# Loading the weights of a layer in portions behind the four tiles of the layer before

**Profile.** One profiled execution on the slowest core, in us unless ns is written; L12 is line 12 of the kernel. 1 busy time (PEld: TensorE's weight loads), 2 busy tenths in 40 slices (PEclk: granted clock), 3 DMA queues, 4 the chain that ended last, 5 costly groups with the idle time before them and its releaser, 6 DMA issues.

```text
span 765.2 us, 24393 instructions; the slowest of 8 cores (750.2 to 765.2 us)
## 1 busy us (share of the span) xinstructions
PE 646.3 (84%) x10028; PEld 445.6 (58%) x10036; DVE 505.4 (66%) x1067; ACT 405.3 (53%) x727; POOL 415.9 (54%) x767
## 2 busy tenths in 40 slices
PE   6995789999889987999998998998668657898884
PEld 5773256666556665756666665666437514666663
DVE  4675477878757865787877786875246544766842
ACT  3672255656555745575756574656336113566552
POOL 3001677767756766586867776775036026556520
PEclk9898699999989998999999999999869657999997
DMA  8300511111522123302420341111030030000000
GB/s 144 96 2 20 161 44 38 47 42 45 156 55 51 44 49 128 80 16 70 162 66 23 91 149 37 46 37 44 2 110 1 0 91 1 1 2 1 2 2 14
DMA packets 29998, 41.53 MB, mean 54 GB/s; under 512 B 5656, under 2 KB 19008, under 8 KB 29120
## 3 DMA queue, kind: packets, MB, share of 16 engines
q1 hardware_dynamic: 29456, 39.91, 19.1%
q10 hardware_dynamic: 432, 0.07, 0.1%
HBM read 22.13 MB, written 0.26 MB: 29 GB/s over the span
## 4 chain that ended last, share of the span: by engine, by line
PE 62%; DVE 18%; issue 7%; ACT 6%; POOL 5%; DMA 0%; DVEq 0%; POOLq 0%; ACTq 0%
PE proj L1132 16%; PE sc L1132 11%; PE acc L1132 10%; PE turn L1132 7%; PE ops L1132 5%; PE turn L1266 4%; PE turn L1365 3%; DVE ssq L933 2%; PE turn L1314 2%; DVE rcs L939 2%; PE turn L1193 2%; DVE rcs L940 2%; DVE a_nmax L877 2%; PE acc L1136 2%; DVE fT L991 1%
## 5 line engine op out<-in xcount | busy, mean ns | idle before, releaser
L1132 PE MATMUL proj<-wqkv,hT 128*128 128x512 f32 x336 | 188.0, 653 | 14.5 <-DVE rcs L940 8.1
L561 POOL TENSOR_TENSOR rcs<-rcs 128x512 f32<-128x512 f32 x112 | 141.7, 1271 | 93.3 <-DVE rcs L940 92.0
L574 POOL TENSOR_TENSOR rcs<-rcs,inv 128x512 f32<-128x512 f32 x112 | 114.8, 1049 | 1.6
L933 DVE TENSOR_REDUCE ssq<-region 128x8 f32<-128x512 f32 x112 | 75.6, 675 | 51.7 <-ACT region L673 29.9
L673 ACT ACTIVATE region<-proj 128x512 f32<-128x512 f32 x112 | 66.8, 597 | 52.7 <-PE proj L1132 52.4
L1132 PEld LDWEIGHTS proj<-wqkv,hT 128*128 128x128 f32 x336 | 56.2, 202 | 41.7 <-DVE rcs L940 19.0
L939 DVE TENSOR_TENSOR rcs<-proj,rots 128x512 f32<-128x512 f32 x112 | 76.2, 680 | 0.0
L940 DVE TENSOR_TENSOR rcs<-proj,rots 128x512 f32<-128x512 f32 x112 | 76.1, 679 | 0.0
L1266 PE MATMUL turn<-ident,rcs 128*128 128x128 f32 x448 | 66.1, 283 | 7.7 <-POOL rcs L574 7.7
L1266 PEld LDWEIGHTS turn<-ident,rcs 128*128 128x128 f32 x448 | 53.3, 145 | 32.7 <-issue 16.6
L1132 PE MATMUL sc<-kT,region 64*32 64x64 f32 (+2 forms) x3392 | 56.7, 228 | 18.1 <-issue 17.9
(11 more groups left out here) (203 smaller groups left out, 1329.9 us busy)
## 6 DMA issues: line engine op xcount, KB each, us to landing
v_win<-v_tile SPq DMA_DIRECT2D x96, 130.0 KB, 2.4
wqkv<-in_L0f_wqkv SPq DMA_DIRECT2D x6, 1536.0 KB, 9.0
v_win<-v_tile SPq DMA_DIRECT2D x72, 65.0 KB, 2.1
wo<-in_L0f_wo SPq DMA_DIRECT2D x6, 512.0 KB, 10.0
w<-in_L0f_w SPq DMA_DIRECT2D x6, 341.0 KB
wqkv<-in_L1f_wqkv SPq DMA_DIRECT2D x2, 768.0 KB, 6.7
rows<-in_lb_rows SPq DMA_DIRECT2D x6, 128.0 KB, 4.8
w<-in_L0f_w SPq DMA_DIRECT2D x6, 128.0 KB
```

The costliest lines, as they stand in the source:

```text
L561: pool.tensor_tensor(rc[k % 4], rc[k % 4], rs[k % 4], ALU.add).then_inc(c.summed, 1)
L574: pool.tensor_tensor(v, v, f, ALU.mult).then_inc(c.roped, 1)
L933: dve.tensor_reduce(ssq[:, u % 2, 8 * j:8 * j + 8], sq[k % 2].rearrange("p (h d) -> p h d", d=HD), AX_X, ALU.add).then_inc(c.sum_ready, 1)
L1132: return pe.matmul(o, l, r, start=start, stop=stop, skip_group_check=True)
```

**Timings so far.**

| | before |
|---|---|
| median of 3 runs | 764.5 us (763.71 to 767.35) |
| profiled execution | 767.02 us, span of its slowest core 765.2 us |
| spans of the 8 cores | 750.2 to 765.2 us |
| mean granted TensorE clock of the 8 cores | 0.921 to 0.940 (slowest core 0.921) |
| TensorE busy | 646.3 us, 84% of the span |
| VectorE, GpSimd, ScalarE busy | 66%, 54%, 53% |
| chain that ended last | TensorE 62%, VectorE 18%, issue 7%, DMA 0% |
| DMA queue of the loads | 39.91 MB, 19.1% of 16 engines' span |

**Computes.**

```python
x = x + latent_attention(layernorm(x))            # 16 heads of 8
x = x + six_layers(layernorm(x))                  # the stage of the change
x = x + state_space_block(layernorm(x))
x = x + two_layers(layernorm(x))                  # 8 heads, window 64

# one of the six layers, DIM = 128, HEADS = 16, DIM_HEAD = 64, WINDOW = 32
h = shift_tokens(x)
q, k, v = split(h @ wqkv[l])                      # 128 x 3072 weights
q, k = l2norm(q) * q_scale[l], l2norm(k) * k_scale[l]
q, k = rotary_xpos(q, k)
x = x + local_attention(q, k, v) @ wo[l]          # 1024 x 128 weights
h = layernorm(shift_tokens(x)) * ln_g[l] + ln_b[l]
a, g = split(h @ w1[l] + b1[l])                   # 128 x 682 weights
x = x + (a * gelu(g)) @ w2[l] + b2[l]             # 341 x 128 weights
```

**Change tried.** The load of a layer is split. The 1536 KB of `wqkv` become six loads of 256 KB, one per block of 512 columns, and the 512 KB of `wo` become four of 128 KB. In the six-layer stage a share of layer L+1 is issued behind the windows of each tile of layer L: two portions of `wqkv` behind tile 0; two of `wqkv` and one of `wo` behind tile 1; the same behind tile 2; two of `wo` and `w1` (341 KB) behind tile 3. `w2` and `vec` of layer L+1 are issued behind tile 0 of layer L+1 itself. The buffers and their number stay the same, and each share waits until the layer before has read its buffer. The semaphores now count the portions. The initial loads use the portions as well, one behind the other.

```diff
-                def load_qkv(L):
-                    sp.dma_start(wqkv[:, L % 2, 0:3 * inner], c.wqkv[L]).then_inc(c.w_qkv[L % 2], 16)
-
-                def load_o(L):
-                    sp.dma_start(wo[:, L % 2, 0:c.H // 2, :], c.wo[L].rearrange("(c p) n -> p c n", p=P)).then_inc(c.w_o[L % 2], 16)
-
-                def load_ff(L):
+                def load_qkv(L, pieces):
+                    for j in pieces:
+                        cols = slice(j * CHUNK, (j + 1) * CHUNK)
+                        sp.dma_start(wqkv[:, L % 2, cols], c.wqkv[L][:, cols]).then_inc(c.w_qkv[L % 2], 16)
+
+                def load_o(L, pieces):
+                    src = c.wo[L].rearrange("(c p) n -> p c n", p=P)
+                    for j in pieces:
+                        sp.dma_start(wo[:, L % 2, 2 * j:2 * j + 2, :], src[:, 2 * j:2 * j + 2, :]).then_inc(c.w_o[L % 2], 16)
+
+                def load_w1(L):
                     sp.dma_start(w1[:, L % 2], c.w1[L]).then_inc(c.w_ff[L % 2], 16)
+
+                def load_w2(L):
                     sp.dma_start(w2[:, L % 2, 0:2, :], c.w2[L, 0:2 * P, :].rearrange("(c p) n -> p c n", p=P)).then_inc(c.w_ff[L % 2], 16)
                     sp.dma_start(w2[0:FS[2], L % 2, 2, :], c.w2[L, 2 * P:HID, :]).then_inc(c.w_ff[L % 2], 16)
...
-                def load_late(L):
-                    if L >= 2:
-                        sp.wait_ge(c.proj_full, (L - 1) * T * c.J)
-                    load_qkv(L)
-                    if L >= 2:
-                        sp.wait_ge(c.wo_full, (L - 1) * T)
-                    load_o(L)
-                    if L >= 2:
+                def load_whole(L):
+                    load_qkv(L, range(c.J))
+                    load_o(L, range(c.H // 4))
+                    load_w1(L)
+                    load_w2(L)
+                    load_vec(L)
+
+
+                def load_share(L, k):
+
+                    if k == 0 and L >= 2:
                         sp.wait_ge(c.w2_full, (L - 1) * B)
-                    load_ff(L)
-                    if L >= 2:
+                        load_w2(L)
                         sp.wait_ge(c.xi_ready, (L - 1) * B)
-                    load_vec(L)
+                        load_vec(L)
+                    if not 2 <= L + 1 < c.LAYERS:
+                        return
+                    if k == 0:
+                        sp.wait_ge(c.proj_full, L * T * c.J)
+                        load_qkv(L + 1, (0, 1))
+                    if k == 1:
+                        load_qkv(L + 1, (2, 3))
+                        sp.wait_ge(c.wo_full, L * T)
+                        load_o(L + 1, (0,))
+                    if k == 2:
+                        load_qkv(L + 1, (4, 5))
+                        load_o(L + 1, (1,))
+                    if k == 3:
+                        load_o(L + 1, (2, 3))
+                        sp.wait_ge(c.w2_full, L * B)
+                        load_w1(L + 1)
...
-                        if u % T == 2 and 2 <= u // T + 1 < c.LAYERS:
-                            load_late(u // T + 1)
+                        load_share(u // T, u % T)
...
-                        pe.wait_ge(*arrived(c.w_qkv, u // T, 16))
+                        pe.wait_ge(*arrived(c.w_qkv, u // T, 16 * c.J))
...
-                    pe.wait_ge(*arrived(c.w_o, layer, 16))
+                    pe.wait_ge(*arrived(c.w_o, layer, 4 * c.H))
```

More of the change, by code:

```diff
@@ L482, in layers @@
                 load_rows(0)
-                load_late(0)
+                load_whole(0)
                 if c.LAYERS > 1:
@@ L486, in layers @@
                     load_rows(1)
-                    load_late(1)
+                    load_whole(1)
                 if c.W == QB:
```

**Predicted.** TensorE was taken as the limit in the six-layer stage, delayed by late instructions behind weights. Stands and clock cost 14.2 us; counting half, 764.5 - 7.5 = 757 us, between 749 and 765 us.

**After the run.** The kernel now needs 1.1% less time.

The changed kernel takes 756.9 us against 765.9 us, medians of four runs each; the ratio is 0.9893, with a 95% interval of 0.9851 to 0.9936. It is faster, by 9.0 us, and 757 us had been forecast. Alongside the experiments the kernel before was measured again: the median is 763.1 us in 15 such executions, 6.2 us above the changed kernel. In the profiled executions the mean span of the eight cores went from 758.2 to 751.0 us, and the slowest from 765.2 to 755.5 us.

The account below looks back on a forecast made before the run.

Parts of the forecast that it names:

- Weights arrive early enough, and only what happens while they move matters: Six-layer stage: no listed TensorE wait ends on a weight transfer, so landing earlier or later moves nothing.
- The stands are instructions that come late behind the weights: TensorE's stands of 4.17 us at 208.97 and 4.27 us at 291.16: instructions held up behind the weight traffic.
- 0.65 MB behind each tile in place of 2.5 MB behind one: Behind each tile: 3.5 us of traffic instead of 14, over behind tile 2 before the place where TensorE stands.
- Two of four loads cost time, the later two don't: Clock 0.85 and 0.80 at two load stretches; the two later ones had 1.00 and no long stand.
- How long the load takes: Load behind tile 2: about 2.5 MB at 185 GB/s, 14 us of traffic.
- The size of the gain: Whole kernel: about half of the 14.2 us comes back, counted as 7.5 us.
- The 14.2 us of the slowest core: Two events on the profiled core: stands of 4.17 and 4.27 us plus 5.8 us of lowered clock.
- Why not all comes back: Other cores stand less while the slowest sets the time; a short portion can still meet an instruction fetch.
- The clock: After the stands the granted clock drops to 0.85 over 16 us and 0.80 over 17 us, costing 5.8 us.
- The added issues and waits lie off the path: Load queue: added issues, some 0.6 us each, come behind each tile's windows; new waits concern work already finished.
- The way to the other side: Behind tile 1's windows: one or two stands per layer grow 2 us, plus clock loss, giving 768 us; slower 0.10.

**Why the prediction was right.**

The main cause, as the runs show it: TensorE's instructions come in pages of 16 KB, 256 to a page, over the same transfer engines as the weights. Before the change 2.5 MB of weights stood in line behind one tile of each layer. At two of the four loads, near 208 and 285 us, TensorE was in a run of score products at that time and ran out of instructions until its page came through, for 4.18 us on average over the cores near 285 us; with the change it stands for 1.42 us there, and with no weight loads of layers 2 to 5 at all 1.32 us. The kernel without these loads takes 756.3 us and the changed one 756.9 us; the kernel before took 765.9 us when it was measured alongside the changed one, and 763.1 us alongside the kernel without loads. So the change gets back nearly all that the traffic had cost.

- **Weights arrive early enough, and only what happens while they move matters.** Right. Leaving the loads out altogether brought hardly more than the change did, and the work away from the two places kept its time (380.8 us before, 381.3 after, 380.8 without loads).
- **The stands are instructions that come late behind the weights.** Right, argued then and shown since. On the core with the longest stand, 4.97 us from 285.43 on, no page moved between 284 and 288 us while 1.14 MB of weights did; then a page moved, and TensorE went on. Each of the 262 stands of a microsecond or more of the stage in the six traces comes at the same remainder of the instruction count, 187 of 256. With 96 more instructions ahead of the stage, and the traffic untouched, no core stood near 208 or 286 us and all eight stood near 358 us, for 1.6 to 4.1 us.
- **0.65 MB behind each tile in place of 2.5 MB behind one.** Right, and the spreading is what counts, not the size of a transfer: with the same portions all issued behind one tile the kernel took 763.3 us, as the kernel before (763.1 us), and the stand near 285 us was 3.78 us on average.
- **Two of four loads cost time, the later two don't.** Taken from the profile with no reason given. The reason is where the page boundary falls: at the first two loads behind the 200th of the 272 instructions of a score run, at the other two in its first 150 or so. With the 96 instructions added it fell behind the 240th at the third load, and the long stand was there.
- **How long the load takes.** 14 us had been reckoned for the 2.5 MB, from the 185 GB/s of a stretch of 16 us. That stretch holds some 3 us without traffic at its end; the weights came in some 10 us, from 202.8 to 212.8 us. The step that rests on it, that a short portion is over before the run of scores, held: on seven cores of eight there is no stand near 208 us, and on the one with 1.70 us the traffic had ended by 205.5 us.
- **The size of the gain.** 7.5 us forecast, 9.0 measured, 6.2 against the later executions of the kernel before; the interval of the ratio allows 5 to 11 us. The 14.2 us of the slowest core were 8.4 of stands and 5.8 of clock, and to count half of them was a guess, so the close hit is in part luck. On that core the two intervals with the stands shrank by 9.4 us, 5.6 of them stands; the 3.8 us left over are all that can be put down to the clock. The core came down by 10.4 us (765.2 to 754.8 us), the mean of the cores by 7.2 us, and the slowest core, now another, by 9.7 us.
- **Why not all comes back.** Half right. Other cores did stand less, 6.4 us together at the two places on average against 8.4 on the slowest. But the second reason, that a short portion can still meet a page, isn't what is left in the main: stands of 1.1 to 2.1 us are there with no weights moving at all.
- **The clock.** Right in kind: the granted clock of 0.85 and 0.80 after the stands is 1.00 in the changed kernel.
- **The added issues and waits lie off the path.** Right: the list of waits of SyncE's queue has no wait for a projection or a wo product, and the loads' issues come behind the window copies of their tile.
- **The way to the other side: 768 us, if the short stand behind tile 1 grew by 2 us per stand once weights moved there.** It did not come. Of 2.09 us near 267 us on core 2, 1.80 us are left near 263 us in the changed kernel, although the first of the new portions is issued at 262.0 us: the page moves between 262.5 and 263.8 us, with the transfer engines about half busy (53% from 262 to 264 us). No core stands for over 2.1 us there.

**What to carry to other kernels.**

Where TensorE stops in the middle of a run of small matmuls with nothing to wait for, look at the instruction queue of the transfers and count the instructions between such stops: distances in multiples of 256 say that the program arrives late. Then don't put megabytes of transfers in line at that time; spread them over the work. Smaller transfers alone didn't help here, and moving the page boundaries trades one place for another: after any edit that adds instructions, a kernel can win or lose some microseconds at places that the edit never touched.

**What the runs showed of the hardware.**

- A boundary between pages can cost TensorE 1.1 to 2.1 us with no weights moving, when a run of scores crosses it late: 39 such stands on the eight cores in the kernel without the loads of layers 2 to 5. Not each late boundary does: near 205 us, where it falls behind the 200th of 272 instructions, no core of that kernel stands. TensorE used 256 instructions in some 1.65 us near 282 us.
- The wait that comes on top went with how much stood in line: 2.5 MB gave stands of up to 5.0 us, in one piece or in 13 portions; 1.5 MB up to 2.9 us, at another place; portions of some 0.65 MB at most 2.07 us, and idle engines 2.09 us.
- The two stands of over 4 us on core 2 went with a lower granted clock, 0.85 and 0.80 over the 16 and 17 us around them, against 1.00 in the same stretches of the changed kernel. The other seven cores had 0.80 in the second stretch too, with stands of 3.4 to 5.0 us.
- Some 18% more packets for the same 39.91 MB (34672 for 29456) raised the share of the queue from 19.1% to 20.0% and cost no time that shows.
